# Query loads moved ahead of the numerator store, residual load moved to the start of the stage, in a fused attention, MLP and expert kernel

**Trace summary.** One profiled execution on the slowest core, in us unless ns is written; L12 is line 12 of the kernel. 1 busy time (PEld: TensorE's weight loads), 2 busy tenths in 40 slices (PEclk: granted clock), 3 DMA queues, 4 the chain that ended last, 5 costly groups with the idle time before them and its releaser, 6 DMA issues.

```text
span 1357.6 us, 21399 instructions
## 1 busy us (share of the span) xinstructions
PE 1103.3 (81%) x7272; PEld 807.2 (59%) x7272; DVE 791.9 (58%) x1692; ACT 527.6 (39%) x835; POOL 191.7 (14%) x113
## 2 busy tenths in 40 slices
PE   5666969697887869898997869899898869596947
PEld 3344847475665648475765648576766548374723
DVE  2546556556665646766666646666666645565333
ACT  3313433435352524435362524536363514141422
POOL 1010202020202012121202012121202011111000
PEclk9756988989797979889897969889897979797969
DMA  4929091827374561919284561918375661902113
GB/s 167 211 69 224 33 195 46 182 89 163 108 143 129 137 152 63 223 48 209 92 180 124 137 151 63 208 63 188 114 162 140 145 143 47 163 17 70 47 62 109
DMA packets 150356, 170.17 MB, mean 125 GB/s; under 512 B 9104, under 2 KB 132240, under 8 KB 141840
## 3 DMA queue, kind: packets, MB, share of 16 engines
q1 hardware_dynamic: 143632, 158.79, 47.5%
q10 hardware_dynamic: 6656, 10.50, 4.5%
HBM read 93.75 MB, written 75.50 MB: 125 GB/s over the span
## 4 chain that ended last, share of the span: by engine, by line
PE 46%; DMA 23%; SPq 9%; issue 9%; DVE 7%; ACT 4%; ACTq 1%; DVEq 0%; POOL 0%; POOLq 0%
DMA kq<-scratch_k 14%; PE pq L957 12%; PE pj L943 10%; PE ps L919 8%; SPq L375 5%; PE pt L928 4%; PE pq L865 4%; DMA scratch_nd<-ot 3%; DMA scratch_v<-feat_v 3%; PE pt L853 2%; SPq L364 2%; DVE am L696 2%; DMA b_e<-in_eb 2%; ACT hidden L537 1%; SPq L387 1%
## 5 line engine op out<-in xcount | busy, mean ns | idle before, releaser
L957 PE MATMUL pq<-hT,w_fc 128*128 128x512 f32 x768 | 225.9, 434 | 9.8 <-DVE hT L719 6.2
L919 PE MATMUL ps<-kq 48*128 48x128 f32 x1024 | 144.2, 414 | 106.8 <-DMA kq<-scratch_k 83.0
L712 DVE TENSOR_TENSOR hidden<-xhT,hidden 128x512 fp32r<-128x512 f32 x128 | 100.5, 786 | 216.5 <-ACT hidden L537 216.3
L943 PE MATMUL pj<-w_pj,hidden 128*128 128x256 f32 x1536 | 214.5, 289 | 0.7 <-DVE hidden L712 0.7
L536 ACT ACTIVATE xhT<-pq,col 128x512 f32<-128x512 f32 x128 | 88.0, 687 | 320.8 <-PE pq L957 320.6
L919 PEld LDWEIGHTS ps<-kq 48*128 48x128 f32 x1024 | 122.5, 304 | 144.7 <-issue 130.2
L943 PEld LDWEIGHTS pj<-w_pj,hidden 128*128 128x128 f32 x1536 | 192.1, 189 | 18.6 <-issue 9.8
L696 DVE TENSOR_TENSOR am<-ps,mask 128x512 f32<-128x512 f32 x256 | 164.2, 682 | 57.9 <-PE ps L919 57.7
L957 PEld LDWEIGHTS pq<-hT,w_fc 128*128 128x128 f32 x768 | 149.7, 208 | 41.3 <-issue 7.4
L865 PE MATMUL pq<-zT,w_e 128*128 (+1 forms) x256 | 125.2, 639 | 47.1 <-DMA b_e<-in_eb 47.0
L865 PEld LDWEIGHTS pq<-zT,w_e 128*128 128x128 f32 x256 | 50.6, 206 | 104.6 <-issue 80.0
(11 more groups left out here) (117 smaller groups left out, 1415.5 us busy)
## 6 DMA issues: line engine op xcount, KB each, us to landing
kq<-scratch_q SPq DMA_DIRECT2D x96, 256.0 KB, 9.2
kq<-scratch_k SPq DMA_DIRECT2D x96, 256.0 KB, 15.3
scratch_q<-hidden SPq DMA_DIRECT2D x32, 512.0 KB, 10.7
scratch_k<-hidden SPq DMA_DIRECT2D x32, 512.0 KB, 4.9
scratch_nd<-ot SPq DMA_DIRECT2D x16, 1024.0 KB, 3.9
nd<-scratch_nd SPq DMA_DIRECT2D x48, 256.0 KB, 3.3
x_sb<-in_x SPq DMA_DIRECT2D x16, 512.0 KB, 3.8
scratch_v<-feat_v ACTq DMA_DIRECT2D x16, 512.0 KB, 19.5
```

Source lines behind the costliest of these rows:

```text
L712: nc.vector.tensor_tensor(hidden[:, m % SLOTS, 1], gelub[:, u], hidden[:, m % SLOTS, 0].bitcast(f32), ALU.subtract).then_inc(S["rest_ready ...
L919: last = nc.tensor.matmul(ps[j // 2][:, P * g:P * (g + 1)], group(kd, j, g), group(qd, j, g), start=True, stop=True)
L943: last = nc.tensor.matmul(pj[u][:, D * s:D * (s + 1)], hidden[:, m % SLOTS, a, lo:lo + P], w_pj[:, b, m], start=False, stop=end)
L957: last = nc.tensor.matmul(pq[m % 2][:, :], w_fc[:, b, c, P * m:P * (m + 1)], hT[:, a, c], start=(n == 0), stop=(n == len(order) - 1))
```

**Old kernel.**

| what | value |
|---|---|
| time, median of 3 (lowest to highest) | 1363.65 us (1358.73 to 1365.55) |
| profiled execution, its own time / its span | 1359.37 us / 1357.6 us |
| busy share of PE, DVE, ACT, POOL | 81%, 58%, 39%, 14% |
| mean granted TensorE clock | 0.863 of full speed |
| share of the chain that ended last, by engine | PE 46%, DMA 23%, SyncE's queue 9%, issue 9%, DVE 7% |
| of it, the key loads `kq<-scratch_k` | 14% |
| DMA traffic | 170.17 MB, 125 GB/s over the span |
| issue to landing, median: query / key loads | 9.2 / 15.3 us |
| issue to landing, median: store / reload of the sums | 3.9 / 3.3 us |

**Reference program.**

```python
x = x + attn_layer(layernorm(x))                # first layer
    fq, fk = elu(q) + 1, elu(k) + 1             # q, k, v from a second layernorm, 16 heads x 16
    kv   = einsum('bhnd,bhne->bnde', fk, v)
    qkv  = einsum('bhnd,bnde->bhne', fq, kv)
    attn = qkv / (einsum('bhnd,bnd->bhn', fq, fk.sum(heads)) + 1e-6)
    y = q_x + attn @ wo + bo
    y = y + gelu(layernorm(y) @ fc_w + fc_b) @ proj_w + proj_b
z = layernorm(x)                                # second layer
gates = softmax over the top 2 of 8 of (mean over tokens of z) @ gate_w.T + gate_b
x = x + sum over experts of gates * gelu(z @ expert_w[e] + expert_b[e])
```

**Modification.** The stage QK is split into QL (queries) and KL (keys), each with the same waits as before. KL stays where QK was, and QL goes between M3 and Z, ahead of M4. XL goes from behind VL to right behind XS, at the beginning of the pass. The lines for stages 1 and 18 follow suit.

```diff
-FULL = ["L", "XS", "M1", "J2", "Y", "M2", "DS", "M3", "Z", "D1", "M4", "VL", "XL", "QK", "X", "E", "J7", "F1", "N", "D2", "A2", "F3",
+FULL = ["L", "XS", "XL", "M1", "J2", "Y", "M2", "DS", "M3", "QL", "Z", "D1", "M4", "VL", "KL", "X", "E", "J7", "F1", "N", "D2", "A2", "F3",
         "FX", "R", "VT", "F2", "B0", "H", "B9", "JA"]
-HEAD = ["L", "XS", "M1", "J2", "Y", "M2", "DS", "M3", "Z", "D1", "M4", "VL", "XL", "QK", "E", "X", "J7", "G", "N", "D2", "F1", "A2",
+HEAD = ["L", "XS", "XL", "M1", "J2", "Y", "M2", "DS", "M3", "QL", "Z", "D1", "M4", "VL", "KL", "E", "X", "J7", "G", "N", "D2", "F1", "A2",
...
-                if p.stage == "QK":
...
+                if p.stage in ("QL", "KL"):
+                    n, c, dst, parts = (0, "q", qd, Q_PARTS) if p.stage == "QL" else (1, "k", kd, K_PARTS)
                     for b in range(2):
                         wait(f"ps_full{b}", at(f"ps_full{b}"))
-                    for n, c, dst, parts in ((0, "q", qd, Q_PARTS), (1, "k", kd, K_PARTS)):
-                        wait(f"{c}_out", at(f"{c}_out"))
-                        for hf in range(2):
-                            for r, w in enumerate(parts):
-                                lo = 64 * hf + r
-                                sp.dma_start(dst[lo:lo + KP:len(parts)].bitcast(f32),
-                                             qk_dram[n][w, hf].rearrange("q (d h) t -> d q (h t)", h=H)
-                                             ).then_inc(S[f"{c}_in"], 16)
+                    wait(f"{c}_out", at(f"{c}_out"))
+                    for hf in range(2):
+                        for r, w in enumerate(parts):
+                            lo = 64 * hf + r
+                            sp.dma_start(dst[lo:lo + KP:len(parts)].bitcast(f32),
+                                         qk_dram[n][w, hf].rearrange("q (d h) t -> d q (h t)", h=H)
+                                         ).then_inc(S[f"{c}_in"], 16)
...
-    stages(["XS", "C1", "J2", "C2", "Z", "C3", "C4", "XL", "J7", "E", "F1", "F3", "FX", "F2", "JA"], 18, [])
+    stages(["XS", "XL", "C1", "J2", "C2", "Z", "C3", "C4", "J7", "E", "F1", "F3", "FX", "F2", "JA"], 18, [])
```

More of the change, by code:

```diff
@@ L37 @@
 DEN_EPS = 1e-6
-LAG = {"L": 0, "DS": 0, "D1": 0, "X": 0, "D2": 0, "QK": 1, "VL": 1, "VT": 1, "B0": 1, "B9": 1, "Y": 2, "N": 2, "A2": 2, "R": 2,
+LAG = {"L": 0, "DS": 0, "D1": 0, "X": 0, "D2": 0, "QL": 1, "KL": 1, "VL": 1, "VT": 1, "B0": 1, "B9": 1, "Y": 2, "N": 2, "A2": 2, "R": 2,
        "H": 2, "J7": 3, "JA": 3, "XS": 4, "J2": 4, "Z": 4, "E": 4, "F1": 7, "F3": 7, "FX": 7, "XL": 7, "F2": 7}
-FULL = ["L", "XS", "M1", "J2", "Y", "M2", "DS", "M3", "Z", "D1", "M4", "VL", "XL", "QK", "X", "E", "J7", "F1", "N", "D2", "A2", "F3",
+FULL = ["L", "XS", "XL", "M1", "J2", "Y", "M2", "DS", "M3", "QL", "Z", "D1", "M4", "VL", "KL", "X", "E", "J7", "F1", "N", "D2", "A2", "F3",
         "FX", "R", "VT", "F2", "B0", "H", "B9", "JA"]
-HEAD = ["L", "XS", "M1", "J2", "Y", "M2", "DS", "M3", "Z", "D1", "M4", "VL", "XL", "QK", "E", "X", "J7", "G", "N", "D2", "F1", "A2",
+HEAD = ["L", "XS", "XL", "M1", "J2", "Y", "M2", "DS", "M3", "QL", "Z", "D1", "M4", "VL", "KL", "E", "X", "J7", "G", "N", "D2", "F1", "A2",
         "F3", "FX", "R", "VT", "F2", "B0", "H", "B9", "JA"]
@@ L93 @@
     "q_out": {"D2": 32}, "k_out": {"D2": 32}, "v_out": {"D2": 16},
-    "q_in": {"QK": 96}, "k_in": {"QK": 96}, "v_in": {"VL": 16 * NQ},
+    "q_in": {"QL": 96}, "k_in": {"KL": 96}, "v_in": {"VL": 16 * NQ},
     "nd_out": rounds("nd_out"), "num_in": rounds("num_in"),
@@ L157, in walk @@
     first = ["L", "DS", "D1", "X", "D2"]
-    second = ["QK", "VL", "VT", "B0", "B9"]
+    second = ["QL", "KL", "VL", "VT", "B0", "B9"]
     late = ["XS", "J2", "Z", "E"]
@@ L167, in walk @@
     stages(["D1", "W1", "X", "D2"], 0, [])
-    stages(["DS", "D1", "VL", "QK", "X", "D2", "WS", "VT", "B0", "B9"], 1, [])
+    stages(["DS", "D1", "VL", "QL", "KL", "X", "D2", "WS", "VT", "B0", "B9"], 1, [])
     stages([s.replace("M", "B") for s in without(FULL, "J7", "JA", *late, *last)], 2, [])
```

**Forecast.** TensorE was taken to bound the kernel, waiting for key loads at nearly every pass's end; 2.5 us plus about 1 us of clock, 3.5 us in twelve passes, 42 us, gave 1322 us, range 1285 to 1358 in 8 of 10 cases.

**Effect.** Slower: a run takes 0.92% more time than it did.

The changed kernel takes 1371.36 us (median of 12 runs, 1361.79 to 1377.71) against 1359.16 us for the kernel before, measured beside it (12 runs, 1351.33 to 1365.55). The ratio is 1.0092, 95% interval 1.0065 to 1.0119: slower by about 0.9%. The profiled executions span 1370.8 us after and 1357.6 us before, 13.2 us apart.

A forecast was written before the change was run, and what follows sets the result against it.

The forecast's parts named there:

- The keys would land about 7 us earlier, in time for the first scores: At the pass's end, keys no longer queue behind about 9 us of queries; landing 7 us earlier covers the 5.53 us wait.
- The store would land 3 us later: After the last scores, the store of the sums meets the early queries, in at about 686 us, and lands 3 us later.
- The projection would slip by 2 us and `hn` with it, so that 2.5 us a pass were left: Numerators 3 us late delay the output projection about 2 us; `hn` is ready near 716.5, not 714.43, leaving 2.5 us a pass.
- A shorter pause would keep the clock up, 1 us a pass: At the pass's end, TensorE's shorter wait keeps its granted clock up, gaining about 1 us more a pass.
- The keys would be issued 1 us earlier: On SyncE, key issues lose 3.75 us of query issues ahead but follow the later store: only about 1 us earlier.
- Twelve passes like the one read: Over the whole kernel, the 3.5 us gain of the pass read was taken for twelve passes, 42 us.
- The other side: a store 6 us or more late, the transposes 1.5 us a pass later, 1382 us: Late store makes projection and `hn` slip past the transposes' old start, about 1382 us; chance of slower by over 0.5%: 0.11.

**Why the prediction was wrong.**

The forecast was 1322 us; the changed kernel took 1371.36 us, against 1359.16 us before. The main cause: with all six query loads (1.57 MB) issued at the end of the last scores, the 1 MB store of the sums finds the DMA engines busy with them and lands in 10.6 us (median) instead of 3.9. Reload, division, output projection, the value loads and layernorm hang on that landing. TensorE's waits ahead of the projection rise from 20.9 us to 86.6 us, and this eats most of the 83.0 us of waits for keys that the change does away with. With three of the six loads early and the other three left with the keys, the store landed in 5.0 us and the kernel took 1310.71 us, ratio 0.9662. With all six early and the residual load back in its old place it took 1375.79 us, so the moved residual is not the cause.

Point by point:

- *The keys would land about 7 us earlier, in time for the first scores.* Right in what counts: their median time from issue to landing fell from 15.3 to 9.2 us, in the pass read the last was in at least 5 us earlier against the last scores, and all 83.0 us of waits for them went.
- *The store would land 3 us later.* This step failed, and the runs make it the one that turned the sign. The mechanism was right; the term was mis-sized. It took the 9.2 us that one query load needs from its own issue as the time in which all six are through, counted from the first issue, so that they would be in at about 686 us in the pass that was read. But the last is issued 3.2 us after the first, and six together move at about 145 GB/s, which is 10.8 us. In the same pass of the changed kernel the six were issued from 696.32 us on and held the engines to about 708.4. The store was 6.4 us late in that pass, 6.7 us by the medians.
- *The projection would slip by 2 us and `hn` with it, so that 2.5 us a pass were left.* Both were larger: in the pass read the projection slipped by 3.2 us and `hn` by 5.0 us, so its transposes came 1.2 us later than before, not 2.5 us earlier. The projection also took 4.61 us instead of 3.42, with the granted clock at 0.50 behind the new wait; summed over the kernel its matmuls were busy for 74.8 us instead of 58.5. The Trainium skill, "TensorE: Matmul & The Clock Gate", section "What's actually happening", says that how busy TensorE has been of late sets its clock; the rows agree, 1.00 before the wait and 0.50 in 726 to 728 us.
- *Not seen: the values.* ScalarE waits for the value loads in program order before it makes the query features, and these loads also stand behind the landing of the store: its waits went from 26.9 us to 124.5 us. In the pass read its first exponential came 5.3 us later. VectorE makes its part of the features before it adds the projection's output, and this add came 5.0 us later, 1.4 us behind the end of the projection. So the late store reaches `hn` by two ways, and in this pass the one over the values was the longer. A kernel that frees only one of them was not run.
- *A shorter pause would keep the clock up, 1 us a pass.* Not so: the mean granted clock was 0.864, and 0.863 before. The pass read had one low stretch before, at its end; after, it had one at its end and one in its middle.
- *The keys would be issued 1 us earlier.* They were issued 1.3 us later.
- *Twelve passes like the one read.* They were not alike. In the first five, which have no expert stages, 38.3 us of waits ahead of the projection and 27.5 us for `hn` came in place of 54.2 us for keys, and a pass became 3.3 us longer. In six others it became 1.6 us longer. The three passes that begin a new batch became 16.2 us shorter together. There TensorE's waits for the expert loads (`b_e`) were less, 7.2 us instead of 47.0 with one at the kernel's end counted in, but 17.6 us came back as waits for ScalarE ahead of the same matmuls. These loads landed in 2.5 us instead of 9.8 (median); that this made the three passes shorter is likely, not shown.
- *The other side: a store 6 us or more late, the transposes 1.5 us a pass later, 1382 us.* That is what happened in the pass read (6.4 and 1.2 us). The chance given to a slower kernel, 0.11, was too small. The loss was 12 us and not 18, as the passes at the start of a batch made up for part of it.

The sum over the two profiles closes: TensorE idled 9.7 us less (244.6 against 254.3) and was busy 22.9 us more (1126.2 against 1103.3, of which 16.3 are the projection), together the 13.2 us between the spans. So the waits in the main changed place, and most of the loss is the projection's matmuls at the lower clock behind them.

The two parts of the change work against each other. The residual load alone moved gave 1349.6 us, ratio 0.9931; the query loads alone moved gave 1375.79 us, ratio 1.0132. With the residual load moved and five of the six query loads of a pass left out, the kernel took 1298.27 us, ratio 0.957, so it had some 60 us to gain from an emptier end of the pass.

**What to carry to other kernels.**

An idle stretch of the DMA engines just ahead of a transfer on the critical path is free only for about as many bytes as are through when that transfer is issued: here half of the queries nearly fitted (1310.71 us) and all of them did not (1371.36 us). Size a group of loads by bytes over the rate that such loads show when they have the engines for themselves, not by the landing time of one of them. Count the whole round trip: store, landing, reload, and every other engine that waits for what is issued behind it. Read a pass of each kind before a gain is multiplied by the number of passes: here the first five lost 3.3 us each and the three at the start of a batch gained.

**What the runs showed of the hardware.**

- A second queue did not get the store past the busy DMA engines. The store landed in 10.6 us from SyncE's queue and in 10.6 us from ScalarE's, issued about 5 us behind the first of the six query loads on SyncE's (1.57 MB); with no query loads ahead of it it took 3.9 us. I had expected 4 to 8 us. The Trainium skill, "DMA: Bandwidth & Descriptors", section "Issuing engines are not separate DMA queues", says that transfers of all issuing engines run on the same 16 DMA engines and interleave, so that a second queue saves only issue time. The run agrees as to the time, 1370.35 us against 1371.36. But the two did not share evenly: the rate stayed at 131 GB/s in 706 to 708 us, 5 us after the store's issue, and rose to 360 GB/s only behind 708 us. Why is open.
- The rates at a nearly full DMA share differ by a factor of 2.7: 143 GB/s, in the changed kernel, for the query loads (512-byte pieces of DRAM into 16 partitions at a time), 393 GB/s, in the kernel before, for the store. Whether the pieces or the 16 partitions make the loads slow was not tried.
- Where 0.79 MB of loads stand is worth more than how many bytes a pass moves: with three of the six query loads moved ahead of the store instead of six, the kernel took 60.7 us less; with 1.25 MB a pass left out altogether it took only another 12.4 us less.
